# Slot numbers of the side work of the second attention, one slot for gate and up in the third, and fp32r for the bound and the spread of the combine weights

**Trace summary.** The page is one execution under the profiler, slowest core; times in us unless marked ns, Lnnn a source line. Parts: engine busy times, 40 slices in busy tenths (PEclk is TensorE's granted clock), DMA queues, the critical chain, the costliest instruction groups (busy, mean ns, idle before and its releaser), DMA issues.

```text
span 751.2 us, 11841 instructions
## 1 busy us (share of the span) xinstructions
PE 636.5 (85%) x4356; PEld 276.3 (37%) x4356; DVE 394.1 (52%) x950; ACT 503.3 (67%) x615; POOL 239.9 (32%) x267
## 2 busy tenths in 40 slices
PE   3399899789986578998988879799999999699994
PEld 2123333224433111331221213121167677467772
DVE  2851411674756752444240553920069977977573
ACT  3298799577662479678889968989954554334552
POOL 5442634222134010221200013240045754346563
PEclk9689999999997799999999989999999999989997
DMA  4240013300002410000001660000010000000000
GB/s 152 65 135 3 1 44 94 93 1 2 1 1 56 127 44 1 1 1 0 1 19 26 166 205 5 1 1 1 1 56 1 1 1 1 0 15 14 2 15 14
DMA packets 18580, 25.67 MB, mean 34 GB/s; under 512 B 3224, under 2 KB 10264, under 8 KB 18520
## 3 DMA queue, kind: packets, MB, share of 16 engines
q1 hardware_dynamic: 17016, 21.59, 10.0%
q0 software_dynamic: 640, 2.10, 1.1%
q10 hardware_dynamic: 864, 1.20, 0.6%
HBM read 6.91 MB, written 1.05 MB: 11 GB/s over the span
## 4 chain that ended last, share of the span: by engine, by line
PE 52%; issue 20%; DVE 11%; ACT 10%; POOL 4%; DMA 1%; DVEq 0%; POOLq 0%; ACTq 0%
PE ps L1327 17%; ACT prob L598 10%; PE ps L1302 10%; PE ps L1360 4%; PE ps L1362 4%; PE ps L1361 4%; PE ps L1398 2%; PE ps L1401 2%; PE ps L1399 2%; PE ps L1405 2%; DVE h L917 1%; PE ps L1255 1%; PE ps L1224 1%; DVE h L884 1%; POOL h_lo L426 1%
## 5 line engine op out<-in xcount | busy, mean ns | idle before, releaser
L598 ACT ACTIVATE prob<-ps 128x1024 f32<-128x1024 f32 x400 | 382.8, 1027 | 88.1 <-PE ps L1302 87.0
L1327 PE MATMUL ps<-prob,v_cur 128*32 128x256 f32 (+2 forms) x2304 | 242.4, 488 | 33.8 <-issue 31.7
L1302 PE MATMUL ps<-qaug,kaug 64*128 64x512 bf16 (+3 forms) x896 | 157.8, 375 | 38.2 <-ACT prob L598 17.5
L426 POOL TENSOR_TENSOR h_lo<-h,h_hi 128x512 fp32r<-128x512 f32 x78 | 102.9, 1320 | 129.3 <-ACT h_hi L617 84.5
L1302 PEld LDWEIGHTS ps<-qaug,kaug 64*128 64x128 bf16 x896 | 38.3, 94 | 226.9 <-ACT prob L598 160.8
L842 DVE COPY o_all<-ps 128x512 f32<-128x512 f32 x32 | 22.1, 691 | 147.6 <-PE ps L1327 147.4
L446 POOL TENSOR_SCALAR_AFFINE_SELECT prob<-prob 128x256 f32<-128x256 f32 x128 | 55.0, 449 | 135.5 <-ACT prob L598 134.3
L610 ACT ACTIVATE gate_act<-ps 128x512 f32<-128x512 f32 x72 | 43.1, 599 | 76.4 <-PE ps L1362 76.3
L1327 PEld LDWEIGHTS ps<-prob,v_cur 128*32 128x32 f32 x2304 | 52.1, 109 | 108.7 <-issue 93.7
L1360 PE MATMUL ps<-xT_hi,moe_hi 128*128 128x512 f32 x144 | 69.6, 483 | 5.0 <-DVE h L884 4.6
L917 DVE TENSOR_TENSOR h<-gate_act,ps 128x512 f32<-128x512 f32 x72 | 49.3, 686 | 24.8 <-PE ps L1362 21.1
(11 more groups left out here) (169 smaller groups left out, 688.0 us busy)
## 6 DMA issues: line engine op xcount, KB each, us to landing
kaug<-kpart SPq DMA_DIRECT2D x48, 96.0 KB
qaug<-qpart SPq DMA_DIRECT2D x48, 96.0 KB
moe_raw<-in_moe SPq DMA_DIRECT2D x18, 192.0 KB, 3.9
ctxT<-o_all SPq DMA_DIRECT2D x8, 256.0 KB, 3.5
denT<-o_all POOLq DMA_DIRECT2D x8, 256.0 KB, 4.6
kaug<-kpart SPq DMA_DIRECT2D x24, 64.0 KB
x<-in_x SPq DMA_DIRECT2D x2, 512.0 KB, 6.0
out<-x SPq DMA_DIRECT2D x4, 256.0 KB, 2.3
```

The costliest lines, as they stand in the source:

```text
L426: nc.gpsimd.tensor_tensor(h_lo[:, r, :], h_32[:, r, :], h_hi[:, r, :].bitcast(F32), ALU.subtract)\
L598: nc.scalar.activation(prob[:, g % RING, :, :], ps[:, 2 * (g % SB):2 * (g % SB) + 2, :], ACT.Exp, scale=SCALE[LAYER[i]]).then_inc(sem("exp ...
L1302: last = nc.tensor.matmul(ps[:, buf + a, col:col + count], kaug[half, p, kt * P:(kt + 1) * P], qaug[half, p, first:first + count], start=T ...
L1327: last = nc.tensor.matmul(ps[j:j + VW, O_BANK, col:col + count], v_cur[:, (PAIRS * i + p) % 3, kt, a, :], prob[:, (BASE[i] + p * n + chunk ...
```

**Timings so far.**

| what | before |
|---|---|
| time, median of 3 runs (lowest to highest) | 755.46 us (754.5 to 758.34) |
| profiled execution, its own time / its span | 752.99 us / 751.2 us |
| TensorE busy (share of the span) | 636.5 us (85%) |
| ScalarE busy | 503.3 us (67%) |
| VectorE busy | 394.1 us (52%) |
| GpSimd busy | 239.9 us (32%) |
| 400 exponentials, L598 | 382.8 us, 1027 ns each |
| value products, L1327 | 242.4 us |
| score products, L1302 | 157.8 us |
| chain that ended last, by engine | PE 52%, issue 20%, DVE 11%, ACT 10%, POOL 4%, DMA 1% |

**Reference program.**

```python
x = x + _layernorm(_L0_attn_ref(_layernorm(x), ...))   # 16 heads of 8, causal softmax attention
x = x + _layernorm(_L0_ffn_ref(_layernorm(x), ...))    # silu(x Wg) * (x Wu) @ Wd, 384 hidden, int weights / 127
x = x + _layernorm(_L1_attn_ref(_layernorm(x), ...))   # 16 heads of 8, no mask, +-C weights with learned gates
x = x + _layernorm(_L1_ffn_ref(_layernorm(x), ...))    # router: 16 experts in 4 groups, top 4, plus 2 shared experts
```

**Modification.** In the second attention (instance 1) the projection, the transposes, the feed-forward items and the residual sums go to lower slots, and `PREP[2]`, the slot at which `prepare(2)` begins, goes from 84, past the 72 slots of that attention, to 65. The inverse deviation ahead of `prepare(2)` is computed on VectorE instead of by a GpSimd power. In the third attention (instance 2) gate and up of one item stand in one slot, and an item takes two slots. In `prepare` the bound's matmul reads fp32r operands; for instances that are not chained from the one before (0 and 2) ScalarE makes `absq` and `shT`. The combine weights are split into two fp32r parts instead of three bf16 parts, and the matmul that spreads them over the partitions takes one column of `pick_r`, broadcast, as its weights. The memset of `combT` is cut into four pieces beside the first attention.

```diff
@@ -121,10 +121,10 @@
 V_STEP = 4
-PROJECT = {1: (14, 18), 2: (6, 10), 3: (13, 17)}
-TURN = {1: (38, 40), 2: (32, 34), 3: (38, 40)}
-ITEMS_AT = {1: 43, 2: 38}
-PREP = {1: 25, 2: 84, 3: 84}
+PROJECT = {1: (11, 15), 2: (6, 10), 3: (13, 17)}
+TURN = {1: (30, 32), 2: (32, 34), 3: (38, 40)}
+ITEMS_AT = {1: 35, 2: 38}
+PREP = {1: 25, 2: 65, 3: 84}
@@ -133,8 +133,7 @@
 FINALS_AT = (38, 44, 58)
-GATE_SLOTS = {1: (0, 1, 3, 5, 7, 9), 2: (0, 2, 5, 8, 11, 15)}
-UP_SLOTS = {1: (0, 1, 3, 5, 7, 9), 2: (1, 3, 6, 9, 13, 16)}
+ITEM_SLOTS = (0, 1, 3, 5, 7, 9)
@@ -200,6 +199,7 @@
                                           for i, n in enumerate(("q32", "k32", "absq", "rest_q", "rest_k")))
+        absq_r = at("absq_r", [P, N], F32R, WORK_AT + 2 * N * 4)
@@ -229,8 +229,9 @@
         v_cur = sb("v_cur", [P, 3, TB, 2, VW])
-        pick = sb("pick", [P, E, P], BF16)
-        combT = sb("combT", [P, B, N], BF16)
+        pick = sb("pick", [P, E])
+        pick_r = sb("pick_r", [P, E], F32R)
+        combT = sb("combT", [P, B, N], F32R)
...
@@ -274,9 +275,7 @@
         run = denT[:, RUN_AT:RUN_AT + 2 * TB * (PAD + E)].rearrange("p (n t e) -> p n t e", n=2, t=TB)
-        comb_parts = denT[:, 0:TB * PARTS * E].rearrange("p (t x) -> p t x", t=TB)
-        comb_rest = denT[:, TB * PARTS * E:TB * PARTS * E + TE].rearrange("p (t e) -> p t e", t=TB)
-        comb_bf = denT[:, TB * PARTS * E + TE:TB * PARTS * E + TE + TE // 2].bitcast(BF16).rearrange("p (t e) -> p t e", t=TB)
+        comb_parts = denT[:, 0:2 * TE].rearrange("p (t x) -> p t x", t=TB)
...
@@ -452,14 +451,17 @@
             def beside_first():
+                for b in range(B):
+                    for h in range(NH2):
+                        yield 2 + 4 * (2 * b + h)
+                        nc.gpsimd.memset(combT[:, b, h * HALF:(h + 1) * HALF].bitcast(F32), 0.0).then_inc(sem("comb_init"), 1)
...
-                yield PREP[2]
-                inverse_deviation()
+                yield PREP[2] + 6
@@ -471,7 +473,6 @@
             split_k(0)
-            nc.gpsimd.memset(combT[:, :, :].rearrange("p b n -> p (b n)").bitcast(F32), 0.0).then_inc(sem("comb_init"), 1)
@@ -510,6 +511,14 @@
                 nc.scalar.activation(target[:, h * HALF:(h + 1) * HALF], ps[:, bank, :], ACT.Copy).then_inc(sem(name + "_taken", i), 1)
+            def take_q(i, bank, h):
+                half = slice(h * HALF, (h + 1) * HALF)
+                act.wait_ge(sem("q_ps", i), h + 1)
+                if not CHAINED[i - 1]:
+                    nc.scalar.activation(absq_r[:, half], ps[:, bank, :], ACT.Abs).then_inc(sem("absq_ready", i), 1)
+                nc.scalar.activation(q32[:, half], ps[:, bank, :], ACT.Copy).then_inc(sem("q_taken", i), 1)
@@ -532,9 +541,9 @@
                 yield 0
-                take(i, "q", q32, 6, 0)
+                take_q(i, 6, 0)
                 yield 0
-                take(i, "q", q32, 7, 1)
+                take_q(i, 7, 1)
@@ -549,6 +558,9 @@
                         load_q(act, 0, part)
+                        if part == 0:
+                            act.wait_ge(sem("bound_ps", i), 1)
+                            nc.scalar.activation(shT[:, :], banks(BOUND, 2)[0:H, :], ACT.Copy, scale=-1.0).then_inc(sem("shift_copied"), 1)
@@ -570,7 +582,7 @@
                 high_input("ffn", b, 1, 5)
-                for j, at_slot in enumerate(GATE_SLOTS[i]):
+                for j, at_slot in enumerate(ITEM_SLOTS):
@@ -739,14 +751,13 @@
                 inverse_deviation(by_power[0])
-                yield pair_at(i, k + 5)
+                one, two, three = (3, 6, 10) if i == 1 else (5, 9, 14)
+                yield pair_at(i, k + one)
                 add_scaled(b * TB)
-                yield pair_at(i, k + 9)
+                yield pair_at(i, k + two)
                 moments(x[:, b * TB:(b + 1) * TB, :])
-                if by_power[1] and i == 1:
-                    yield PAIRS
                 inverse_deviation(by_power[1])
-                yield pair_at(i, k + 14)
+                yield pair_at(i, k + three)
@@ -797,10 +808,11 @@
                 step(nc.vector.tensor_reduce(kmax[:, :], k32[:, :], AX.X, ALU.max, apply_absolute_value=True))
-                nc.vector.tensor_scalar(selk[:, :], sel, kmax[:, 0:1], None, ALU.mult).then_inc(sem("selk_ready", i), 1)
+                nc.vector.tensor_scalar(selk[:, :], sel, kmax[:, 0:1], None, ALU.mult).then_inc(sem("selk_ready"), 1)
                 dve.wait_ge(sem("q_taken", i), NH2)
                 nc.vector.tensor_copy(qpart[:, 0, :], q32[:, :]).then_inc(sem("q_step", i), 1)
-                nc.vector.scalar_tensor_tensor(absq[:, :], q32[:, :], -1.0, q32[:, :], ALU.mult, ALU.max).then_inc(sem("absq_ready", i), 1)
+                if CHAINED[i - 1]:
+                    nc.vector.scalar_tensor_tensor(absq_r[:, :], q32[:, :], -1.0, q32[:, :], ALU.mult, ALU.max).then_inc(sem("absq_ready", i), 1)
@@ -812,7 +824,10 @@
                 dve.wait_ge(sem("bound_ps", i), 1)
-                nc.vector.tensor_scalar(shT[:, :], banks(BOUND, 2)[0:H, :], -1.0, None, ALU.mult)
+                if CHAINED[i - 1]:
+                    nc.vector.tensor_scalar(shT[:, :], banks(BOUND, 2)[0:H, :], -1.0, None, ALU.mult)
+                else:
+                    dve.wait_ge(sem("shift_copied"), i // 2 + 1)
@@ -934,17 +949,17 @@
                     low_input("ffn", b, h, bank)
-                for j, at_slot in enumerate(UP_SLOTS[i]):
+                for j, at_slot in enumerate(ITEM_SLOTS):
...
-                        yield pair_at(i, k + UP_SLOTS[i][4])
+                        yield pair_at(i, k + ITEM_SLOTS[4])
                         by_token(2 * b)
                         moments(xn[:, b * TB:b * TB + TC, :], 0, TC)
-                yield pair_at(i, k + UP_SLOTS[i][5] + 3)
+                yield pair_at(i, k + ITEM_SLOTS[5] + 3)
                 sum_out_of_bank(2 * b + 1)
-                yield pair_at(i, k + UP_SLOTS[i][5] + 5)
+                yield pair_at(i, k + ITEM_SLOTS[5] + 5)
@@ -1037,20 +1052,15 @@
                 step(nc.vector.tensor_scalar(comb, c3, ROUTED_SCALE, None, ALU.mult))
-                src = comb
-                for i in range(PARTS):
-                    yield
-                    step(nc.vector.tensor_copy(comb_bf, src))
-                    step(nc.vector.tensor_copy(comb_parts[:, :, i * E:(i + 1) * E], comb_bf))
-                    if i + 1 < PARTS:
-                        step(nc.vector.tensor_tensor(comb_rest, src, comb_bf, ALU.subtract))
-                        src = comb_rest
+                yield
+                step(nc.vector.tensor_copy(comb_parts[:, :, 0:E].bitcast(F32R), comb))
+                step(nc.vector.tensor_tensor(comb_parts[:, :, E:2 * E].bitcast(F32R), comb, comb_parts[:, :, 0:E], ALU.subtract))
...
-                    nc.vector.tensor_copy(combT[0:PARTS * E, b, h * HALF:(h + 1) * HALF], ps[0:PARTS * E, (5, 6)[h], :]).then_inc(sem("combT_ready"), 1)
+                    nc.vector.tensor_copy(combT[0:2 * E, b, h * HALF:(h + 1) * HALF], ps[0:2 * E, (5, 6)[h], :]).then_inc(sem("combT_ready"), 1)
@@ -1081,7 +1091,7 @@
                 yield from feed_forward(i, ITEMS_AT[i])
-                yield from residual_and_norm("attn1", b, ITEMS_AT[i] + UP_SLOTS[i][5] + 7, i, (power, True), statistics=False)
+                yield from residual_and_norm("attn1", b, ITEMS_AT[i] + ITEM_SLOTS[5] + 7, i, (power, power), statistics=False)
@@ -1098,8 +1108,10 @@
                 split_weights(6, 12)
+                dve.wait_ge(sem("pick_loaded"), 16)
+                nc.vector.tensor_copy(pick_r[:, :], pick[:, :])
                 yield pair_at(3, COMB_AT + 2)
-                dve.wait_ge(sem("comb_init"), 1)
+                dve.wait_ge(sem("comb_init"), 2 * B)
@@ -1271,13 +1283,13 @@
                 yield k + BOUND_AT
-                pe.wait_ge(sem("absq_ready", i), 1)
-                pe.wait_ge(sem("selk_ready", i), 1)
+                pe.wait_ge(sem("absq_ready", i), 1 if CHAINED[i - 1] else NH2)
+                pe.wait_ge(sem("selk_ready"), i + 1)
...
-                    last = nc.tensor.matmul(ps[0:H, BOUND + c, :], selk[:, :], absq[:, c * HALF:(c + 1) * HALF], start=True, stop=True)
+                    last = nc.tensor.matmul(ps[0:H, BOUND + c, :], selk[:, :], absq_r[:, c * HALF:(c + 1) * HALF], start=True, stop=True)
@@ -1402,7 +1414,7 @@
                 c, n = item_of(q)
-                nc.tensor.matmul(ps[:, bank, :], pick[:, n - ES, :], combT[:, c // NH2, c % NH2 * HALF:(c % NH2 + 1) * HALF],
+                nc.tensor.matmul(ps[:, bank, :], pick_r[:, n - ES:n - ES + 1].to_broadcast([P, P]), combT[:, c // NH2, c % NH2 * HALF:(c % NH2 + 1) * HALF],
@@ -1433,12 +1445,8 @@
                     gate(m, ffn_weights(n, 0), halves(0, c))
-                    if i == 2:
-                        yield 0
                     if j == FH + 1:
                         transpose_sum(2 * b, DOWN)
-                        if i == 2:
-                            yield 0
@@ -1465,7 +1473,7 @@
```

(12 more changed lines are left out.)

**Estimate beforehand.** Two stretches, the start and the gap before the third attention, were taken as bound by one chain with TensorE nearly idle. Terms -3.2 - 4 - 2.5 = -9.7 us gave 746 us, range 738 to 753.

**Outcome.** The kernel now needs 0.74% less time.

| | before | after |
|---|---|---|
| median | 755.36 us (8 runs) | 749.87 us (8 runs, 747.15 to 751.08) |
| ratio, 95% interval | | 0.9926 (0.991 to 0.9942) |
| profiled execution, time / span | 752.99 / 751.2 us | 750.73 / 749.0 us |
| TensorE / ScalarE / VectorE / GpSimd busy | 636.5 / 503.3 / 394.1 / 239.9 us | 630.9 / 507.0 / 391.8 / 237.2 us |
| 400 exponentials | 382.8 us | 382.7 us |

The change gains 5.5 us (0.7%); 9.7 were forecast, to 746.

A forecast was written before the change was run, and what follows sets the result against it.

The forecast's parts named there:

- the slots: Second attention's side work moved to lower slots: a shorter wait before the third attention, less added costs; net about -4 us.
- the gap: Between second and third attention: rest_q 3.3 instead of 15.3 us after the bank's copy, shT gone; 12.0 + 1.2 = 13.2 us less.
- The start: Preparation at the kernel's start: absq (2.05 us) and shT (1.21) leave VectorE's unbroken chain for ScalarE; about 3.2 us saved.
- The price in the second attention: Costs of the moved work there: about 4 us TensorE work, some 4 us bank wait, 1.5 us later evacuations.
- TensorE's work: Transposes and projections moved out of the gap are paid inside an attention TensorE already fills; about 4 us.
- the first bank: Second attention: both reciprocals (3.35 us each) and both products precede the first bank evacuation; TensorE waits some 4 us longer.
- the rest: Later bank evacuations in the second attention: another 1.5 us lost.
- The bound in fp32r for the two chained attentions: Bound's matmuls inside full attentions: two passes replace four fp32 passes, 1.3 us saved by each, -2.5 us in all.
- Gate and up in one slot: Third attention: pairing gate and up leaves the same TensorE work; called 0.
- The combine weights: Spread of the combine weights over the partitions: its matmul stays one pass of 512 columns; called 0.

**Why the prediction had the direction right and its largest term wrong.**

The kernel went from 755.36 to 749.87 us where 746 was forecast. The main cause of the outcome is a gain of about 10 us outside the new slots of the second attention, of which these slots gave 5 back. With these slots alone put back the kernel took 744.63 us. The forecast had the slots as a gain of 4 us: less time between the second and the third attention (the gap, forecast -13.2), paid for in part inside the second attention (+9.5). The step that failed most is the gap, which shrank by 7.6 us; the price inside the attention came to 8.0 to 11.3 us, as forecast in sum but not in its terms.

**The start, forecast -3.2 us for absq and shT off VectorE: the right way, and smaller.** The first exponential came 2.0 us sooner (35.65 to 33.68). VectorE's rest_q became shorter (3.13 to 1.94 us), but the cast behind it took 2.49 us where it had taken 0.7, beside GpSimd's subtraction of 2.98 us: the collision moved to the next instruction. The Trainium skill, in "SBUF — State Buffer", section "SBUF: two separate sides", says that VectorE and GpSimd share a port pair as "an exclusive lock, not a bandwidth split", and that one then blocks the other; the trace agrees, with 2.49 against 0.7 us for the same cast, which ended 0.54 us after GpSimd's subtraction. With the whole bound put back (VectorE, fp32) the kernel took 753.18 us, so this part carries 3.3 us, and the start is where the trace shows it.

**The gap, forecast -13.2 us: it shrank by 7.6** (last exponential of the second attention to the first of the third, 30.1 to 22.5). Of this the slots carry about 5.8, since with the old slots in the changed kernel it was 28.3. Three things were missed:

- Slots 69 to 71 put the projections between the last value products, at 1.12 us for each half, and the second half of the query projection waits behind them. All of them run after the last exponential has begun, so they are paid in the gap: the last products ended 6.1 us after the last exponential began, where it had been about 2.9.
- The copy of the last bank stood behind the cast of the queries, which ran into GpSimd as at the start (2.38 us for 0.7). VectorE's rest_q began 11.2 us after the last exponential; it had been 18.2, and the forecast amounted to about 6.
- SyncE issues DMAs in the order of its program: the late bank store held the six key copies, and these (6.88 us) held the shift, 3.2 us behind the flag instead of 1.0. The Trainium skill, in "DMA: Bandwidth & Descriptors", section "Anatomy of one DMA — SWDGE (gpsimd) path", says that the wait for a semaphore happens on the issuing sequencer before dispatch; the trace agrees, the key copies whose first part was ready at 237.0 us were issued at 245.05, behind the store. Being late, they were also issued beside the last three of ScalarE's six query copies, and the first three of them took 1.23 to 1.80 us each. With the copy moved ahead of the wait for the queries the first four took 0.59 to 0.73 us, the shift followed the flag in 1.4 us, the gap was 20.6 us, and the kernel took 743.32.

**The price in the second attention, forecast +4 for TensorE's work, +4 for the first bank and +1.5 for the rest.** The wait at the first bank was foreseen to the tenth: it grew by 4.1 us, from 2.95 to 7.03. Its price was not: with the second reciprocal put back behind the bank's copy, and nothing else, the kernel took 743.7 us, 6.2 less, and the attention's length fell from 114.1 (110.8 to 113.0 in three other executions of the same code) to 105.2 us. The stall is followed by a stretch at a lower granted clock, 0.77 and not 0.87, in which the same 120 matmuls took 2.2 us longer. The later waits grew by 2.9 us and not 1.5 (all waits for a bank 18.6 us against 11.7 with the old slots, of which the first bank is 4.0). The term for the moved work was too large for this stretch: with the reciprocal put right the attention is 1.3 us longer than with the old slots (105.2 and 103.9, one execution each), not 4. Only the transposes are paid in it (about 1.3 us of matmuls); the projections fell into the gap, as said. That the sum of the three terms fits is therefore luck.

**Together.** With both the reciprocal and the bank copy moved, the kernel took 740.8 us, 3.8 less than with the old slots, though the intervals of these two overlap; from the first exponential of the second attention to the first of the third there passed 125.7 us against 132.2. The forecast's -4 had the loss at the first bank in it; without that loss its terms give -8. So even with both losses mended, the new slots brought about half of what its terms say. The two losses come from the order of VectorE's instructions.

**The gain outside these slots, about 10 us** (754.8 to 744.63 us on one chip), was forecast as 5.7, 3.2 at the start and 2.5 in the bound's matmuls. Between the profiled executions of the kernel before and of the changed kernel with the old slots, 2.8 us of it lie at the start, 1.8 in the gap, 2.0 in the third attention and 4.6 after the last exponential; the second attention and the fourth lose 1.1 and 1.2. Only the 3.3 us of the bound are shown by a run of their own. Of the 4.6 us about 3 lie behind the split of the combine weights, with TensorE's clock at 0.96 there against 0.92 before, and five of the seven profiled executions of the changed code are without them. What brings the rest stays open.

**The bound in fp32r for the two chained attentions, forecast -2.5 us: not seen.** With fp32 put back the third attention took 154.6 us, against 154.7, and the first 84.6 in both. The matmuls did get cheaper (16 of 654 ns became 8 of 397), but inside an attention that did not show.

**Gate and up in one slot, forecast 0: right.** With them apart again the kernel took 749.85 us.

**The combine weights, forecast 0: the matmul as said, the split missed.** The spread stayed one pass, but the split lies on a chain for which TensorE waits before the 38th of the 72 items. Eight steps of VectorE became two, and TensorE's wait went from 4.03 to 2.99 us. From the last exponential to the transposes of the split weights there passed 111.1 us before and 109.7 after (109.5 to 109.7 in six further traces), so the split is worth about 1.4 us. From there to the end the changed code took 94.4 or 94.5 us in five traces and 91.8 in two, at a granted clock of 0.92 and 0.96; before it was 94.8.

**What to carry to other kernels.**

When side work is moved to an earlier slot, work out for every engine what now stands ahead of the next bank copy, not only whether the work is ready. An integer map from slots to places (here eight places for 72 slots) can move a long instruction over a boundary for a shift of three slots: here a second reciprocal of 3.35 us came ahead of the first bank copy. And before an overlapped tail is counted, look where its pieces stand against the last exponential, and follow the queue that issues its DMAs: SyncE issues them in the order of its program, so one store that became late delayed every transfer behind it.

**What the runs showed of the hardware.**

- Here a stall of TensorE cost more than its length. For 4.1 us more of waiting the kernel lost 6.2 us (743.7 against 749.87), with the granted clock at 0.77 instead of 0.87 in the stretch behind it.
- The clock is not the same in each execution of the same code: in four traces the second attention took 110.8 to 114.1 us at a mean granted clock of 0.94 to 0.90.
- One VectorE cast of 128x1024 from float32 to bf16 takes 0.7 us alone and 2.4 to 2.5 us when a GpSimd subtraction had started before it; it then ended about 0.54 us after the subtraction. Where the cast started first, 0.12 us ahead of a GpSimd cast, it kept its 0.68 us, and GpSimd's took 1.45 us instead of 1.04.
- SyncE needed 6.88 us to issue six small copies between SBUF tensors: up to 1.80 us for each of the first three, while ScalarE issued copies too, and 0.61 us for the last. The next six, with no copy of ScalarE beside them, took 4.03 us, 0.59 us each but for the first. Such issues are a cost on a chain that waits for the last of them.
